# A chain of attention, feed-forward and expert stages: order of the turns in attention, two banks in the de-pooling, GpSimd's work moved

**Profiler page.** One profiled execution on the slowest core, in us unless ns is written; L12 is line 12 of the kernel. 1 busy time (PEld: TensorE's weight loads), 2 busy tenths in 40 slices (PEclk: granted clock), 3 DMA queues, 4 the chain that ended last, 5 costly groups with the idle time before them and its releaser, 6 DMA issues. The chain is left out here.

```text
span 1509.8 us, 37147 instructions
## 1 busy us (share of the span) xinstructions
PE 1293.7 (86%) x13707; PEld 855.9 (57%) x13707; DVE 953.6 (63%) x2842; ACT 610.6 (40%) x1343; POOL 336.1 (22%) x1014
## 2 busy tenths in 40 slices
PE   3888887837858887997998887899999958999998
PEld 3777765624536773443666775435788844444443
DVE  5777737876456766998336876624777754555454
ACT  3666644651236662222344554642444421111111
POOL 1222210220033430000113331423565550000000
PEclk9999997967968997999999998756999988999999
DMA  9400000000000000000000000001000000000000
GB/s 288 104 3 3 3 2 1 2 1 1 2 1 2 3 3 1 1 1 1 1 1 2 3 3 2 1 1 57 3 3 3 3 1 0 8 15 7 7 7 15
DMA packets 26393, 21.14 MB, mean 14 GB/s; under 512 B 5936, under 2 KB 22640, under 8 KB 26224
## 3 DMA queue, kind: packets, MB, share of 16 engines
q1 hardware_dynamic: 25216, 18.67, 4.4%
q10 hardware_dynamic: 1008, 0.16, 0.1%
HBM read 16.74 MB, written 2.10 MB: 12 GB/s over the span
## 5 line engine op out<-in xcount | busy, mean ns | idle before, releaser
L311 DVE TENSOR_REDUCE neg_max<-ps 128x8 f32<-128x1024 f32 (+1 forms) x264 | 253.9, 962 | 167.6 <-PE ps L570 163.8
L559 PE MATMUL ps<-qTm,kT 32*128 32x512 f32 (+1 forms) x1056 | 247.7, 543 | 28.0 <-DVE neg_max L311 15.0
L570 PE MATMUL ps<-kT,qTm 32*128 32x128 f32 x3200 | 242.7, 287 | 0.2 <-DVE kT L332 0.2
L570 PEld LDWEIGHTS ps<-kT,qTm 32*128 32x128 f32 x3200 | 218.8, 199 | 6.2 <-issue 3.6
L476 ACT ACTIVATE probs<-ps,bias_col 128x512 f32<-128x512 f32 (+1 forms) x192 | 159.2, 829 | 123.3 <-PE ps L578 123.3
L674 PE MATMUL ps<-probs,v_wide 128*32 128x128 f32 x3200 | 116.2, 278 | 33.1 <-DVE o_sb L350 28.3
L1734 PE MATMUL ps<-kv_all,ctx_all 128*128 128x512 f32 x256 | 134.1, 606 | 5.2 <-DVE kv_all L1648 5.2
L559 PEld LDWEIGHTS ps<-qTm,kT 32*128 32x128 f32 x1056 | 83.9, 187 | 88.2 <-issue 44.9
L1672 ACT ACTIVATE kv_all<-ps,b_col 128x512 f32<-128x512 f32 x64 | 44.0, 687 | 218.8 <-PE ps L1712 218.8
L1712 PE MATMUL ps<-q_all,ctx_all 128*128 128x512 f32 x256 | 132.4, 600 | 0.0
L1648 DVE TENSOR_SCALAR kv_all<-ps,b_col 128x512 f32<-128x512 f32 x64 | 48.0, 750 | 116.5 <-PE ps L1712 116.5
(11 more groups left out here) (371 smaller groups left out, 2562.3 us busy)
## 6 DMA issues: line engine op xcount, KB each, us to landing
ctx_all<-in_ctx SPq DMA_DIRECT2D x4, 1024.0 KB, 10.5
x_all<-in_x SPq DMA_DIRECT2D x4, 512.0 KB, 6.7
out<-x_all SPq DMA_DIRECT2D x8, 256.0 KB, 2.3
ctx_all<-in_W1T SPq DMA_DIRECT2D x1, 1024.0 KB, 5.1
tap_w<-in_conv_wT SPq DMA_DIRECT2D x1, 768.0 KB
w_l<-in_w SPq DMA_DIRECT2D x2, 256.0 KB
rope<-in_c_rope SPq DMA_DIRECT2D x1, 256.0 KB
cls_mask<-in_amask SPq DMA_DIRECT2D x1, 256.0 KB
```

Of the source, the lines that this page charges most:

```text
L311: nc.vector.tensor_reduce(neg_max[:, k, H2 * u:H2 * u + H2].rearrange("p (a h) -> p a h", a=2), ps[:, 4 * u:4 * u + 2, 0:N].rearrange("p a ...
L559: nc.tensor.matmul(score_bank(g), kT[rows_of(g), k, :], qTm[rows_of(g), k, 0:N], start=not masked_scores, stop=False, skip_group_check=True)
L570: last = nc.tensor.matmul(pair_of(u, g)[:, 128 * i:128 * i + 128], qTm[rows_of(g), k, 128 * i:128 * i + 128], kT[rows_of(g), k, :], start= ...
```

**Timings so far.**

| | before |
|---|---|
| median of 3 runs | 1514.12 us (1513.02 to 1522.76) |
| the profiled execution's own time, and its span | 1511.47 us, 1509.8 us |
| busy: TensorE, its weight loads, VectorE, ScalarE, GpSimd | 86%, 57%, 63%, 40%, 22% |
| mean granted clock of TensorE | 0.916 of full speed |
| TensorE, VectorE and GpSimd busy, 90 to 120 us (L0) | 25.83, 22.65 and 7.37 of 30 us |
| the same, 270 to 300 us (de-pooling) | 26.98, 26.32 and 7.27 of 30 us |
| the same, 480 to 510 us (L2) | 26.81, 21.95 and 12.73 of 30 us |
| the same, 750 to 780 us (projections of L3) | 30.00, 11.07 and 4.90 of 30 us |
| the same, 840 to 870 us (L3) | 26.33, 24.04 and 9.90 of 30 us |
| the same, 1110 to 1140 us (L4) | 30.00, 22.81 and 16.35 of 30 us |
| the same, 1290 to 1320 us (experts) | 30.00, 15.04 and 0.00 of 30 us |
| from one batch to the next: L0, de-pooling, L2, L3, L4 | 5.39, 2.00, 3.47, 3.85, 5.72 us |

**Computes.**

```python
x = x + attention16(ctx, layernorm(x), b, valid)          # L0: 16 heads, keys and values are ctx's halves
x = x + ffn(layernorm(x), w1, w2)                         # 8 linear experts summed
x = x + depool(layernorm(x), ctx, patch_lens, W_in, ...)  # W_in, and a decaying sum over patches,
                                                          # picked by a cumulative sum of the lengths
x = x + route_and_attend(layernorm(x), ...)               # L1: top 15 tokens of 128, 16 heads, rope, ffn
x = x + attention8(ctx, layernorm(x), mask, b)            # L2: 8 heads
x = x + bit_ffn(layernorm(x), ...)                        # quantised, depthwise convolution, silu
x = x + attention8_out(ctx, layernorm(x), W_src, W_tgt, W_out, ...)   # L3: projected queries, keys, values, output
x = x + mla(rmsnorm(x), ...)                              # L4: 16 heads, latent keys, causal, output projection
x = x + moe(rmsnorm(x), gate_w, W1, W2, ...)              # 4 experts, top 1
```

**Modification.**

- Attentions: GpSimd no longer copies queries and keys; TensorE turns them from where they lie. The weighted sums are turned at the head of the turning step, and VectorE divides them right after its first maximum, ahead of masking the queries and copying the keys. In the raw attentions (L0, L2) the maxima are turned into bank 6, after the keys, and the masking of the queries waits for ScalarE's copy of the maxima in the division's place; in the post attentions (L1, L3, L4) they stay in bank 7, at the very head of the step. The bookkeeping by single banks (`raw_bank`, `final_bank`, `raw_free`, `final_free`) is new, but with the value `pairs` for each attention it names the banks and waits of before.
- De-pooling: the products `ends` and `counts` alternate between two banks each (4 and 7, 5 and 1), and TensorE takes them at the head of its step; the turned rows use bank 0 alone.
- Projections of L3: GpSimd no longer copies ctx ahead of the turning.
- Experts: GpSimd's addition of a group of four batches waits for the choice of that group.

```diff
+        def turned_max(post):
+
+            return bank_b[7][:, 800:928] if post else bank_b[6][:, 512:640]
+
+        def max_turned(post):
+
+            return "last_turned" if post else "first_turned"
...
             def take_qT(b, k):
                 dve.wait_ge(*after("first_turned", b + 1))
-                done(dve, "scores", b - RING, count, 2)
+                if not post:
+                    if b < 2:
+                        dve.wait_ge(*after("early_nmT", b + 1))
+                    else:
+                        done(dve, "nmT_ready", b - 2, count)
+                done(dve, "scores", b - RING, count, final_jobs(L))
                 nc.vector.tensor_tensor(qTm[:, k, 0:N].rearrange("p (i q) -> p i q", i=per),
...
                 dve.wait_ge(*after("last_turned", b + 6))
-                done(dve, "nmT_ready", b + 3, count)
+                if post:
+                    done(dve, "nmT_ready", b + 3, count)
                 link(nc.vector.reciprocal(inv_den[:, k % 2, 0:heads], got[:, :, dh]))
                 link.end()
...
                 at(2, take_max, 0)
+                at(6, take_o)
                 at(1, take_qT)
                 at(1, take_kT)
                 if post:
                     at(7, take_oT)
-                at(6, take_o)
                 if post:
                     at(8, add_post)
                 at(2, take_max, 1)
...
-                src = ctx_all[:, b, 0:D] if raw else qk_tiles[:, b, 128:256] if L == "L1" else kv_all[:, b, 0:D]
-                done(pool, "first_turned", b - 2, count)
-                nc.gpsimd.tensor_copy(key32[:, k % 2, :], src).then_inc(sem("k_row"), 1)
-                if not raw:
-                    nc.gpsimd.tensor_copy(row32[:, k % 2, :], qk_tiles[:, b, 0:128] if L == "L1" else q_all[:, b, :]).then_inc(sem("q_row"), 1)
                 if L in BIASES:
-                    done(pool, "last_turned", b - 4, count)
+                    done(pool, max_turned(post), b - 4, count)
                     spots = nm3[:, (k + 2) % RING, :].rearrange("p (g c) -> p g c", g=4)[:, :, 8:11]
...
             def take_nmT(b, k):
-                act.wait_ge(*after("last_turned", b + 3))
-                done(act, "scores", b - RING, count, 2)
+                act.wait_ge(*after(max_turned(post), b + 3))
+                done(act, "scores", b - RING, count, final_jobs(L))
                 if L in BIASES:
-                    done(act, "raw_scores", b - 2, count, 2)
-                nc.scalar.activation(nmT[:, k, :], bank_b[7][:, 800:928], ACT.Copy).then_inc(sem("nmT_ready"), 1)
+                    done(act, "raw_scores", b - 2, count, raw_jobs(L))
+                nc.scalar.activation(nmT[:, k, :], turned_max(post), ACT.Copy).then_inc(sem("nmT_ready"), 1)
...
+            def query_rows(b, k):
+                return row32[:, k % 2, :] if raw else qk_tiles[:, b, 0:128] if L == "L1" else q_all[:, b, :]
+
+            def key_rows(b):
+                return ctx_all[:, b, 0:D] if raw else qk_tiles[:, b, 128:256] if L == "L1" else kv_all[:, b, 0:D]
...
+                def max_read():
+                    done(pe, "nmT_ready", at_one - 3, count)
+                    if L in BIASES and at_one in (1, 2):
+                        pe.wait_ge(*after("early_nmT", at_one))
+                early = L in BIASES and at_one < 2
+
+                def turn_max(last):
+                    if not (item(3) or early):
+                        return last
+                    if L in BIASES and item(1):
+                        done(pe, "bias_set", item(1)[0], count)
+                    if item(3):
+                        done(pe, "nm_split", item(3)[0], count)
+                    slot = item(3)[1] if item(3) else (at_one - 2) % RING
+                    return nc.tensor.transpose(turned_max(post), nm3[:, slot, :], identb[:])
+
+                max_read()
+                done(pe, "o_scaled", at_one - 6, count)
+                done(pe, "pv_ready", at_one - 5, count)
+                last = turn_max(None) if post else None
+                if item(6):
+                    b, k = item(6)
+                    for half in range(2):
+                        last = nc.tensor.matmul(ps[:, 7, 256 + W * half:256 + W * half + W],
+                                                pv[:, k % 2, 128 * half:128 * half + 128],
+                                                pv_pick[:, 0 if heads == 16 else 1, 0:W], start=True, stop=True)
+                if last is None:
+                    pe.sem_inc(sem("last_turned"), 1)
+                else:
+                    last.then_inc(sem("last_turned"), 1)
+
                 done(pe, "q_masked", at_one - 1, count)
                 done(pe, "kT_ready", at_one - 1, count)
                 if post:
@@ -624,50 +714,29 @@
                     last = nc.tensor.transpose(ps[:, 6, 256:384], o_sb[:, k % 2, :], ident[:])
                 if item(1):
                     b, k = item(1)
-                    done(pe, "q_row", b, count)
-                    done(pe, "k_row", b, count)
-                    nc.tensor.transpose(ps[:, 6, 0:128], row32[:, k % 2, :], ident[:])
-                    last = nc.tensor.transpose(ps[:, 6, 128:256], key32[:, k % 2, :], ident[:])
+                    if L == "L0":
+                        context_loaded(pe, b)
+                    if raw:
+                        done(pe, "q_row", b, count)
+                    nc.tensor.transpose(ps[:, 6, 0:128], query_rows(b, k), ident[:])
+                    last = nc.tensor.transpose(ps[:, 6, 128:256], key_rows(b), ident[:])
+                if raw:
+                    last = turn_max(last)
                 if last is None:
                     pe.sem_inc(sem("first_turned"), 1)
                 else:
                     last.then_inc(sem("first_turned"), 1)
 
-                done(pe, "nmT_ready", at_one - 3, count)
-                done(pe, "o_scaled", at_one - 6, count)
-                done(pe, "pv_ready", at_one - 5, count)
-                last = None
-                if L in BIASES and item(1):
-                    done(pe, "bias_set", item(1)[0], count)
-                early = L in BIASES and isinstance(at_one, int) and at_one < 2
-                if early and at_one == 1:
-                    pe.wait_ge(*after("early_nmT", 1))
-                if isinstance(at_one, int) and at_one == 2 and L in BIASES:
-                    pe.wait_ge(*after("early_nmT", 2))
-                if item(3) or early:
-                    slot = item(3)[1] if item(3) else (at_one - 2) % RING
-                    if item(3):
-                        done(pe, "nm_split", item(3)[0], count)
-                    last = nc.tensor.transpose(bank_b[7][:, 800:928], nm3[:, slot, :], identb[:])
-                if item(6):
-                    b, k = item(6)
-                    for half in range(2):
-                        last = nc.tensor.matmul(ps[:, 7, 256 + W * half:256 + W * half + W],
-                                                pv[:, k % 2, 128 * half:128 * half + 128],
-                                                pv_pick[:, 0 if heads == 16 else 1, 0:W], start=True, stop=True)
-                if last is None:
-                    pe.sem_inc(sem("last_turned"), 1)
-                else:
-                    last.then_inc(sem("last_turned"), 1)
-
             def weighted(b, k):
...
                 done(pe, "v_ready", b, count)
                 done(pe, "pv_ready", b - 1, count)
-                done(pe, "nmT_ready", b + 2, count)
+                if post:
+                    done(pe, "nmT_ready", b + 2, count)
                 done(pe, "o_scaled", b - 1, count)
...
+        def ends_bank(b):
+
+            return 4 + 3 * (b % 2)
+
+        def counts_bank(b):
+
+            return 5 - 4 * (b % 2)
...
         def depool_tensor(pe):
             def ends(b, k):
                 pe.wait_ge(sem("dp_lens"), b + 1)
-                wait_reuse(pe, after("dp_bound"), b, 1)
-                nc.tensor.matmul(ps[:, 4, 0:128], lens_rep[:, k % 2, :], upper[:], start=True,
+                wait_reuse(pe, after("dp_bound"), b, 2)
+                nc.tensor.matmul(ps[:, ends_bank(b), 0:128], lens_rep[:, k % 2, :], upper[:], start=True,
                                  stop=True).then_inc(sem("dp_ends"), 1)
 
             def counts(b, k):
                 pe.wait_ge(sem("dp_bound"), b + 1)
-                wait_reuse(pe, after("dp_hot"), b, 1)
-                nc.tensor.matmul(ps[:, 5, 0:128], bound_rep[:, k % 2, :], upperb[:], start=True,
+                wait_reuse(pe, after("dp_hot"), b, 2)
+                nc.tensor.matmul(ps[:, counts_bank(b), 0:128], bound_rep[:, k % 2, :], upperb[:], start=True,
                                  stop=True).then_inc(sem("dp_counts"), 1)
 
             def matrix(b, k):
...
-            steps(pe, B, [(4, matrix), (4, turn_rows(pe)), (5, total), (2, counts), (0, ends)])
+            def turn(b, k):
+                pe.wait_ge(*after("normed", b + 1))
```

(57 more changed lines are left out.)

85 lines of the change are left out of this document (53 added, 32 removed).

**Estimate beforehand.** The prediction took the kernel as a chain of stages, each bound by its own loop. Its terms, -2 +9 -2 -6 -5.5, summed to -6.5 us, so 1507.5 us, range 1495 to 1517.

**Effect.** Slower: a run takes 0.87% more time than it did.

The changed kernel takes 1529.40 us (median; 1522.53 to 1532.80) against 1513.02 us of the kernel before beside it: ratio 1.0087, 95% interval 1.0066 to 1.0107. The medians lie 16 us apart; by the ratio, which this text goes by, the change costs about 13 us, where 6.5 us less was forecast. The execution that was profiled is the shortest of the seven, so the two traces differ by 11 us only.

The account below looks back on a forecast made before the run.

Parts of the forecast that it names:

- the de-pooling: De-pooling stage: two banks for each of two products remove VectorE's 0.24 us wait per batch; 0.19 us times 32, 6 us saved.
- the experts' start: Ahead of the experts: GpSimd's additions, held back until the first choice, leave VectorE's small-step chain alone; 5.5 us less.
- the sum: Whole kernel, added stage by stage: -2 +9 -2 -6 -5.5 = -6.5 us, so about 1507.5 us.
- The first attention turns round on ScalarE's exponentials with two score banks, which do not change: 0: First attention (L0): its loop is bound by ScalarE's exponentials and two unchanged score banks, so the change gives 0.
- the gain of 2 us in the third attention (L2): Third attention: maxima go to another bank and the division does not wait; about 0.06 us a batch, 2 us saved.
- The loop in L3: 8-head attention on cross keys: division before masking waits for ScalarE's copy; 3.85 becomes 4.2 us a batch, 9 us lost.
- The 2 us for the copies taken off GpSimd: Cross projections and last attention, TensorE nearly full: removing GpSimd's copies saves fractions of a microsecond at stage starts, about 2 us.
- The groups inside the expert stage: Expert stage: inside the groups GpSimd's held-back additions meet slack, so no gain was counted there.
- The strongest way to a slower time: 16-head attention also caught by the loop, 0.4 us a batch, de-pooling held by TensorE: about 1526 us; slower by over 1%: 0.07.

**Why the prediction was wrong.**

The change was forecast to save 6.5 us and cost about 13: the changed kernel takes 1.0087 of the time before (1.0066 to 1.0107). The gains that were forecast came: the de-pooling gave 10.0 us for 6, the experts' start 6.3 for 5.5. Against them stood three losses of some 27 us together, of which the sum had one third. With all three put back the kernel took 1501.74 us, 0.9908 of the time before (0.9884 to 0.9931); 1.0087 less 0.9908, of 1513 us, is 27 us, give or take 5 by the two intervals. The three losses are the order of two waits, a merged loop of mask and score matmuls, and the new orders of VectorE and TensorE in L3; they are the main cause of the outcome.

- **The swapped waits: the step "The first attention turns round on ScalarE's exponentials with two score banks, which do not change: 0" failed for L0, and so did the gain of 2 us in the third attention (L2).** The exponentials themselves did not change (mean 1024 ns after, 1023 before). But the change, in a part of the diff that is not shown above, also puts the wait for the weighted sums, long met, ahead of the exponentials' wait for the scores, which comes last, and in the same way the wait for GpSimd's split ahead of the maxima's wait for the raw scores. In L2 the scores' last matmuls ended at 503.65 us and the exponential began at 503.78; with only the order of these waits put back, matmuls ending at 502.58 us were followed at 502.64. In L0 the exponential started 0.14 us behind its scores instead of 0.08, and VectorE's maximum 0.12 us behind its raw scores instead of 0.05. The second matters too, as L0 does not turn round on the exponentials alone: ahead of TensorE's next scores the gap that repeats in every batch (0.47 us before) ended with VectorE's maximum, and in the changed kernel the gaps end with the maximum and with the exponential in turn. The 0.06 to 0.07 us stand twice in every batch, so L0's batch went from 5.39 to 5.51 us and L2's from 3.47 to 3.55. With the order put back alone the kernel took 1.0040 of the time before, about 7 us less than with the whole change; L0's batch was 5.39 us again and L2's 3.43: the forecast gain of 0.06 us a batch was there underneath (0.04 measured). In L4 the delay is in the trace too, but TensorE is full there, and the batch got shorter (5.72 to 5.65 us). Which of the two swaps costs how much was not measured, and which instruction carries the first of two waits is not in the records, so why the order counts is argued only. The Trainium skill, Perfetto Trace Analysis, Identifying Dependency Chains, says that "instructions waiting on multiple engines may have EventSemaphore instructions inserted prior to the instruction with additional wait conditions"; that would fit a wait which is cheap when met early and dear when it is the one that ends last, but the runs show only the 0.06 us.

- **L1 was missing from the sum.** The text ahead of the prediction took the new bookkeeping by single banks to leave the banks and waits of before; but with it, in a part of the diff that is not shown there, the loop of the mask matmuls had been joined with that of the score matmuls. Before, six full-width mask matmuls were followed by both groups' scores; after, three masks, one group's scores, three masks, the other group's scores. The first group's 32-row matmuls then have the engine to themselves for 1.05 us, and one half, from one exponential to the next, takes 5.41 us instead of 4.29. Eight halves with a loss of 1.1 to 1.2 us each make about 9 us, and L1 went from 65.0 to 74.4 us. With the masks put first again alone, L1 took 64.8 us and the kernel 1.0027 of the time before, 9 us less than with the whole change. The Trainium skill, TensorEngine Tiling (Array Packing), Key Properties, states that different tiles can execute in parallel and that changing the tiling mode drains TensorE; the trace agrees with the first, as scores of two groups run side by side wherever nothing full-width stands between them, and with the second as far as the masks begin only when the lone scores have passed, 1.05 us later.

- **The loop in L3 was seen rightly and was also worth more than its term.** Forecast: dividing ahead of the masking puts ScalarE's copy of the maxima into VectorE's loop, 4.2 us a batch; measured 4.16, with VectorE idle for 0.69 us until that copy. The term was 9 us; the loop's 0.31 us times 32 is 10, and the stage grew by 12.6. The 2.6 above the 10 went along with a lower clock: the mean granted clock of the stage was 0.92 instead of 0.95. What the forecast did not have is that TensorE's order closes a second loop: with VectorE's order put back alone the batch took 4.38 us and the kernel 1.0181 of the time before, since the masking then waited for keys that are turned behind the maxima; with TensorE's order put back alone it stayed at 4.16 us. Only with both put back, and the two causes above with them, did it take 3.84 us. By difference of the ratios the two orders are worth about 11 us (27 less 7 less 9, to within some 6); L3 as a stage took 143.0 us with all put back, 10.2 less than with the whole change. The two were not put back without the rest.

- **The de-pooling was right in its mechanism and sized too small.** Two banks for each product were to take VectorE's wait of 0.24 us out of a batch of 2.00, with TensorE as the limit at 1.81: 6 us. The batch fell to 1.73 us and the stage by 10.0. TensorE was no limit at its old 26.98 busy us of 30: its records fill 29.89 us of 30 after, and VectorE 30.00. The busy share before held time that shrank when the work was packed closer: 1.80 busy us a batch became 1.72. The second bank and TensorE's new order in its step were not tried apart.

- **The experts' start was right.** Holding GpSimd's additions back was to give 5.5 us. From VectorE's first small step on the rows' moments ahead of the experts to the first step that uses the result it took 9.4 us before and 3.1 after, 6.3 less; steps that took 1.14 to 1.25 us while GpSimd added take 0.18 to 0.19. Each was about as long as one of GpSimd's eight additions (9.89 us for eight, 1.24 for one). The additions were not held back alone in any run. The Trainium skill, GPSIMD Engine Reference, Specifications, states that GpSimd's interfaces to SBUF are shared with VectorE, with contention where a DVE instruction has two SBUF inputs or runs in a 2-port mode; the trace agrees with the first, as the small steps with two inputs grew and the one with a single input kept its 0.17 us. Four larger steps behind them, which scale one input of 128x128, took 1.42 us together before and 0.88 after.

- **The 2 us for the copies taken off GpSimd came, but not for the reason given.** The projections of L3 and L4, both taken as full of TensorE, were to give a fraction of a microsecond at each stage start. The projections gave 0.1 us, and L4 gave 0.07 us in every batch, 2 us over 32. With both new orders put back and GpSimd's copies still gone L4's batch was 5.71 us, nearly the 5.72 of before: the gain came from the orders, and that the sum fits is luck. The groups inside the expert stage, forecast as nothing, gave 0.6 us.

- **The strongest way to a slower time failed as a mechanism, though its 1526 us lay near the measured 1529.** It had the loop of L3 in the 16-head attention L4 too; L4's batch got shorter, and the time came from the waits and from L1. L4 does catch a loop, but only with VectorE's order put back against TensorE's: 5.87 us a batch.

What stays open: with all three causes put back L0 as a stage was still 4.9 us longer in the profiled execution than before (205.8 against 200.9), although its batch is 5.39 us again. Four slow exponentials at its start, each 1.1 to 1.2 us late, make 4.5 us of it; the last section tells what the records show of them. The projections of L3 took 81.5 us there instead of 79.6, with TensorE busy throughout: the mean granted clock was 0.94 in them instead of 0.96, about 10 us at the 1.2 GHz level instead of 6. So the clock has a share in the outcome that no run separates. The seven executions of the changed kernel have mean granted clocks of 0.905 to 0.913, and the shortest of them has the highest; the profiled one of the kernel before has 0.916. Whether the change itself lowers the clock is not shown.

**What to carry to other kernels.**

Put the semaphore that is met last first in the order of an instruction's waits, and read a diff for the order of waits as for the order of work: in a loop bound by hand-over 0.06 us twice a batch cost 7 us. Where matmuls on 32 rows run side by side, group all full-width matmuls ahead of them; a merged loop that computes the same can part them, here at 1.1 us for each half of the scores. Before one step is moved ahead on an engine, which may then stand idle at it with other work ready, as VectorE did here for 1.19 us, follow the loop from that step's last wait back to the engine itself, in each stage that shares the code, and for each of the moved orders alone as well as together.

**What the hardware showed beyond that.**

At the start of L0 with all three causes put back, TensorE's matmuls took nearly twice their time, while the column of the granted clock reads 1.00. TensorE's timeline there, one pair of score matmuls:

```profile
41.86 1.09 PE L622 MATMUL ps<-qTm,kT 32*128 32x512 f32 x2
41.92 1.06 PE L634 MATMUL ps<-kT,qTm 32*128 32x128 f32 x8
```

The same in the kernel with the whole change:

```profile
39.75 0.62 PE L616 MATMUL ps<-qTm,kT 32*128 32x512 f32 x2
39.82 0.61 PE L628 MATMUL ps<-kT,qTm 32*128 32x128 f32 x8
```

And the stretch of 38 to 44 us with all three put back (length, busy us and count of TensorE, its weight loads, VectorE, ScalarE and GpSimd, granted clock, DMA share, GB/s):

```profile
38.00:44.00 6.00, 4.70 (x59) 3.99 (x53) 2.12 (x3) 2.10 (x4) 0.79 (x4) 1.00 0.38 81
```

Exponentials came every 3.80 us (35.81, 39.61, 43.41, 47.21) instead of every 2.70, about 1.1 us more for each, and from 51.14 us on at 2.70 again. The 1.00 is no reading there: this trace's records of the granted clock begin only at 50.5 us from the span's start, in the kernel with the whole change at 35.0 us, and ahead of its records the column shows 1.00. In the run with only L1's masks put back the records begin at 35.6 us and hold such a stretch: from 38 to 42 us the granted clock is 0.63, most of it the level of 1.2 GHz, one exponential there comes 3.80 us behind the one before, and the same two rows are as long as above:

```profile
40.30 1.10 PE L618 MATMUL ps<-qTm,kT 32*128 32x512 f32 x2
...
40.37 1.06 PE L630 MATMUL ps<-kT,qTm 32*128 32x128 f32 x8
```

So the four slow exponentials were in all likelihood a stretch at 1.2 GHz that the records miss. The edits alone do not bring it: with waits, masks and VectorE's order put back, which leaves L0 the same program, the first eight exponentials came 2.70 us apart. Why one execution starts L0 at the lower level and another does not is not shown. Before the column of the granted clock is read for the start of a launch, single durations of the same matmul should be compared.
